# Value products of attentions 1 and 3 issued in two halves of 256 queries

**Profile.** How to read it: one execution, slowest core, us unless ns; L and a number is a source line. 1 busy time by engine, 2 the same in 40 slices (tenths; PEclk the granted TensorE clock), 3 DMA queues, 4 the chain that set the end, 5 groups by cost and what they waited for, 6 DMA issues and landing times. The chain is left out here.

```text
span 6654.2 us, 71572 instructions
## 1 busy us (share of the span) xinstructions
PE 5686.5 (85%) x26050; PEld 2007.0 (30%) x26050; DVE 3786.9 (57%) x5874; ACT 2749.1 (41%) x5228; POOL 1470.4 (22%) x708
## 2 busy tenths in 40 slices
PE   6979999996979999659898988976769999978777
PEld 2323343342323333222222222222322333323333
DVE  4557777773447777118888878861228777730000
ACT  2333333332216666305565655651115666651111
POOL 0014333340005666200000000000005666650000
PEclk8989999998979999878999999997878999999999
DMA  2232333332113232120000000002123223210000
GB/s 97 98 124 84 89 99 88 86 94 84 55 51 77 63 66 54 61 70 16 18 17 15 18 18 15 17 9 76 57 76 73 59 57 66 53 61 29 19 23 21
DMA packets 447451, 373.74 MB, mean 56 GB/s; under 512 B 160511, under 2 KB 351844, under 8 KB 446424
## 3 DMA queue, kind: packets, MB, share of 16 engines
q1 hardware_dynamic: 447088, 369.12, 20.8%
HBM read 233.49 MB, written 135.01 MB: 55 GB/s over the span
## 5 line engine op out<-in xcount | busy, mean ns | idle before, releaser
L2174 DVE TENSOR_REDUCE att_part<-att_scores 128x1 f32<-128x423 f32 (+1 forms) x2304 | 1190.6, 579 | 426.2 <-PE att_scores L2021 424.8
L2138 ACT ACTIVATE att_prob<-att_scores 128x512 f32<-128x512 f32 (+1 forms) x1920 | 993.9, 601 | 549.6 <-PE att_scores L2033 549.2
L1690 ACT ACTIVATE att_prob<-att_scores 128x512 f32<-128x512 f32 (+1 forms) x1664 | 868.5, 601 | 537.3 <-PE att_scores L1614 534.9
L2157 POOL TENSOR_TENSOR att_acc<-att_acc,att_prob 128x1024 f32<-128x1024 f32 (+1 forms) x416 | 984.4, 2366 | 442.1 <-ACT att_prob L2138 440.1
L1763 DVE TENSOR_REDUCE att_part<-att_scores 128x1 f32<-128x401 f32 (+1 forms) x2048 | 1013.7, 565 | 81.8 <-PE att_scores L1596 73.8
L2021 PE MATMUL att_scores<-att_k,att_q 97*128 97x423 f16 (+1 forms) x2304 | 817.1, 358 | 84.1 <-DMA att_q<-in_c_q 60.1
L1596 PE MATMUL att_scores<-att_k,att_q 127*128 127x401 f16 (+1 forms) x2048 | 667.7, 348 | 99.0 <-DVE att_part L1763 49.9
L2033 PE MATMUL att_scores<-att_q,att_k 98*128 98x512 f16 (+1 forms) x1920 | 722.3, 383 | 13.6 <-ACT att_prob L2138 13.4
L2157 POOL TENSOR_TENSOR att_acc<-att_prob 128x1024 f32<-128x1024 f32 x32 | 75.7, 2364 | 2932.4 <-ACT att_prob L2138 2932.4
L1614 PE MATMUL att_scores<-att_q,att_k 128*128 128x512 f16 (+1 forms) x1664 | 618.3, 386 | 101.6 <-issue 61.0
L1264 POOL TENSOR_TENSOR scan_z<-scan_r,scan_states 128x512 f32<-128x512 f32 x256 | 410.1, 1602 | 1106.5 <-DVE scan_states L1297 1090.2
(11 more groups left out here) (300 smaller groups left out, 6634.6 us busy)
## 6 DMA issues: line engine op xcount, KB each, us to landing
v<-scan_val SPq DMA_DIRECT2D x96, 256.0 KB, 2.3
att_v<-v SPq DMA_DIRECT2D x32, 768.0 KB
mix_plane<-in_mask SPq DMA_DIRECT2D x16, 800.5 KB, 6.7
att_k<-k1hi SPq DMA_DIRECT2D x32, 400.2 KB
att_k<-k3hi SPq DMA_DIRECT2D x32, 400.2 KB
scan_x<-in_ctx_t SPq DMA_DIRECT2D x12, 1024.0 KB, 8.8
att_spread<-recips SPq DMA_DIRECT2D x32, 256.0 KB
o<-att_out SPq DMA_DIRECT2D x32, 256.0 KB, 2.1
```

The source lines that it names most:

```text
L1690: nc.scalar.activation(prob[g % NP][0:kw, h, :], src[0:kw, n % RING2, :], ACT.Exp).then_inc(exped, 1)
L2138: nc.scalar.activation(prob[g % NP][0:kw(kt), h, :], scores2[0:kw(kt), n % RING2, :], ACT.Exp).then_inc(exped, 1)
L2157: nc.gpsimd.tensor_tensor(acc[s % 2][0:kw(kt)], so_far[0:kw(kt), 0:PH, :], prob[g % NP][0:kw(kt), 0:PH, :], ALU.add).then_inc(padded, 1)
L2174: nc.vector.reduce_max(part[q % 2][:, hc, piece:piece + 1], scores1[:, bank["piece", p], 0:PIECE], AX.X).then_inc(reduced, 1)
```

**Timings so far.**

| what | before |
|---|---|
| time, median of 3 runs (lowest to highest) | 6652.05 us (6651.62 to 6652.78) |
| time of the profiled execution | 6655.87 us |
| its span in the trace | 6654.2 us |
| TensorE matmuls busy, of the span | 85% |
| VectorE busy | 57% |
| ScalarE busy | 41% |
| GpSimd busy | 22% |
| granted TensorE clock, 5100 to 5500 us (attention 3) | 1.00 |

**Reference program.**

```python
scores = jnp.einsum('bhtd,bhsd->bhts', Q, K) * scale
scores = jnp.where(mask, scores, -jnp.inf)
attn = jax.nn.softmax(scores, axis=-1)
out = jnp.einsum('bhts,bhsd->bhtd', attn, V)
```

**Patch.** The value products of a tile are issued in two calls, each for 256 of the 512 queries. The first comes after the second shifted product of the current tile and the piece that may follow it, the second where all of them were. The bank is started by the first half of the first tile and stopped by the second half of the last one; the semaphore `mixdone` is raised after the second half. In the last two rounds, which have no shifted products, both halves follow one another.

```diff
-                def mix(s, kt):
+                def mix(s, kt, half):
                     g = s * NT + kt
-                    if kt == 0:
+                    if kt == 0 and half == 0:
                         pe.wait_ge(vloaded[s % 2], 16 * VLOADS * (s // 2 + 1))
                         if s:
                             pe.wait_ge(sumsout, s)
                     pe.wait_ge(exped, (g + 1) * QUAD)
+                    queries = slice(half * T // 2, (half + 1) * T // 2)
                     for h in range(QUAD):
-                        ins = nc.tensor.matmul(sums[32 * h:32 * h + 32, :], V[s % 2][0:kw(kt), kt, 32 * h:32 * h + 32],
-                                               prob[g % NP][0:kw(kt), h, :], start=kt == 0, stop=kt == NT - 1,
+                        ins = nc.tensor.matmul(sums[32 * h:32 * h + 32, queries], V[s % 2][0:kw(kt), kt, 32 * h:32 * h + 32],
+                                               prob[g % NP][0:kw(kt), h, queries], start=kt == 0 and half == 0,
+                                               stop=kt == NT - 1 and half == 1,
                                                tile_position=(0, 32 * h))
-                    ins.then_inc(mixdone, 1)
+                    if half:
+                        ins.then_inc(mixdone, 1)
...
                             if issued < pieces_by(g):
                                 next(one)
                                 issued += 1
+                            if h == 1 and g >= LAG:
+                                mix(*divmod(g - LAG, NT), 0)
                     if g >= LAG:
                         ms, mk = divmod(g - LAG, NT)
-                        mix(ms, mk)
+                        if g >= G:
+                            mix(ms, mk, 0)
+                        mix(ms, mk, 1)
                         if mk % 2 or mk == NT - 1:
                             count(ms, mk)
```

**Outcome.** The kernel now needs 0.82% more time.

| what | before | changed |
|---|---|---|
| time, median | 6652.41 us (6651.62 to 6653.36, 4 runs) | 6709.01 us (6695.69 to 6714.95, 4 runs) |
| ratio to before | | 1.0082, 95% interval 1.0069 to 1.0096 |
| span of the profiled execution | 6654.2 us | 6706.7 us |

A forecast was written before the change was run, and what follows sets the result against it. The prediction took TensorE's instruction stream to bound attentions 1 and 3. From 6652 us it added 106 for a second visit per tile and took off 20 for filled waits: 6738 us, range 6685 to 6790.

The forecast's parts named there:

- TensorE bounds both attentions: Attentions 1 and 3: TensorE's instruction stream sets the pace, idle only 13.1 us ahead of score pieces in 800 of attention 3.
- 106 us for the additional passage, 0.22 us in each of 480 tiles: Value products of attentions 1 and 3: two visits take 1.32 us per tile instead of 1.10, 106 us more.
- 20 us given back, at most some 27: TensorE's waits for score banks in both attentions: the inserted half fills part, 20 us taken, at most some 27.
- Faster, if the passages cost nothing within the stream: Rival: entering and leaving hide behind bank waits, all waits go, about 6625 us; chance of faster by over 0.2% 0.11.

**Why the prediction was right or wrong.**

The prediction said 6738 us, 6685 to 6790, slower with a chance of 0.81. The kernel took 6709.01 us against 6652.41, slower by 0.8%.

**Main cause.** TensorE sets the pace in attentions 1 and 3, and each tile's value products now make it change from the full array to its four column groups and back (a passage each way) twice instead of once. That put some 112 us on its stream, and filled waits gave back only some 51. A pair of passages costs about 0.20 to 0.22 us at full clock: a half followed by a score product holds TensorE 0.57 us, one followed by further column-group work 0.46 us, and entering takes 0.09 us. With both halves issued side by side, so that the shorter matmuls stay and the additional passage goes, the kernel took 6638.87 us against 6650.9 before, and the value products' stretches were within 2.8 us of before. With the value products whole but moved away from the counting products, so that every second tile has the additional passage and none an additional matmul, it took 6693.54 us. With four quarters, three additional pairs of passages, it took 6942.39 us. So the passages are the loss, and not the halves. A passage changes the column groups and the element type (fp16 to fp32) together; which of the two costs was not separated.

**TensorE bounds both attentions.** This held. ScalarE waited for it as long after the change as before (250.2 and 245.2 us in 800), and each tile became longer by what TensorE was given more.

**106 us for the additional passage, 0.22 us in each of 480 tiles.** This held within some us. The timeline of the changed kernel has the 1.32 us per tile, for 1.10 us before, that was worked out ahead. Summed from start to start over both attentions, the value products took 69 us longer and entering them the second time 480 x 0.09 = 43 us, 112 us together, 0.23 us a tile: two halves issued apart take 2 x 0.456 = 0.91 us ahead of such work where the whole takes 0.88, which is the rest beside the passages.

**20 us given back, at most some 27.** This is the step that failed. The attentions grew by 61.3 us, so about 112 - 61 = 51 us came back, two and a half times the term and twice its bound. With 51 in its place the sum would have been 6652 + 106 - 51 = 6707 us; the stated range was wide enough to hold the measured time all the same. The bound was read from the idle column, 13.1 us in 800. That column begins where a matmul's listed duration ends, and the listed 0.34 us of a piece reach 0.16 us beyond the next possible start. Measured from start to start the waits of before were 21.2 us in 600 of attention 1 and 21.8 us in 800 of attention 3, and 0.0 and 3.2 us after. The largest, in attention 3, were one of 1.07 us per step, where VectorE's normalising multiply stands ahead of the reductions that free the score banks; after the change 0.15 us of it were left.

A part lies in the end of each attention, which the prediction left out. Here the idle column did show it, in the page before:

```profile
L2033 PE MATMUL att_scores<-att_q,att_k 98*128 98x512 f16 (+1 forms) x1920 | 722.3, 383 | 13.6 <-ACT att_prob L2138 13.4
```

When the first-pass pieces have run out, TensorE waited for ScalarE's exponentials ahead of each tile's fourth shifted product. The timeline of the kernel before in attention 1:

```profile
2705.61 1.07 PE L2044 MATMUL att_sums<-att_prob,att_v 128*32 128x512 f32 x8
2706.61 0.82 PE L2033 MATMUL att_scores<-att_q,att_k 98*128 98x512 f16 x3
2707.77 0.39 PE L2033 MATMUL att_scores<-att_q,att_k 98*128 98x512 f16 x1 [0.34 <-ACT att_prob L2138]
2708.09 1.06 PE L2044 MATMUL att_sums<-att_prob,att_v 128*32 128x512 f32 x8
```

and of the changed kernel:

```profile
2729.02 0.64 PE L2045 MATMUL att_sums<-att_prob,att_v 128*32 128x256 f32 x8
...
2730.13 0.64 PE L2045 MATMUL att_sums<-att_prob,att_v 128*32 128x256 f32 x8
...
2731.24 0.64 PE L2045 MATMUL att_sums<-att_prob,att_v 128*32 128x256 f32 x8
```

Such a tile went from 2.48 us (2705.61 to 2708.09) to 2.22 us (2729.02 to 2731.24), second visit included. There, where TensorE does wait, the change is a gain; from the last piece to the last value product attention 1 took 56.3 us before and 52.1 after, attention 3 68.0 and 62.7: 9.5 us in all. From start to start, the waits in the two ends were 19 us before and none after, and ahead of the ends 40 us before and 3 after. Counted in this way 56 us went, 5 more than the growth of the attentions leaves.

**Faster, if the passages cost nothing within the stream.** The prediction gave this some 6625 us. It did not happen. Leaving cost 0.11 us behind every half and every quarter that a score product followed. The other half of that way, that nearly all waits go, came true: the kernel was saved 51 us and still lost.

**What to carry to other kernels.**

On an engine that sets the pace, price what is inserted by the kind of its neighbours: here a step between fp16 products on the full array and fp32 products on the column groups cost about 0.1 us each way however little stood between, so work on the same groups belongs together. Read TensorE's waits from start to start and not from the idle column, because listed durations overlap the next instruction and hide short waits; here the column ahead of the pieces showed 10.0 + 13.1 us in the two stretches where the starts show 21.2 + 21.8. An insertion that fills waits pays where there are waits (the end of each attention, the tile behind the normalising multiply), and costs in the other tiles, so it should be made only there; such a kernel was not run.

**What the runs showed that was not expected.**

The stretch between attention 1's last value product and attention 2's first, the same code in every kernel, came out near 300 or near 310 us. The rows are of the kernel before and of the one with the halves side by side; columns are those of the row of stretches above. Kernel before, 310.2 us from 2726.1 to the first value product of attention 2 at 3036.3:

```profile
2726.00:3033.00 307.00, 169.45 (x342) 64.45 (x335) 63.08 (x89) 25.27 (x40) 0.00 (x0) 0.69 0.21 69
```

Halves side by side, 297.4 us from 2723.7 to 3021.1:

```profile
2724.00:3031.00 307.00, 169.16 (x413) 63.87 (x407) 76.30 (x115) 35.19 (x58) 0.00 (x0) 0.75 0.22 70
```

TensorE is busy only about half of it, and the granted clock, a mean over stretches at 2.4 and at 1.2 GHz, is 0.69 or 0.75. The changed kernel took 300.8 us there (0.73), the one with value and counting products together in the middle 296.6 (0.75), the one with whole value products in the middle 309.8 (0.69) and the one with quarters 310.2 (0.68). So 13 us of a difference can come from a stage that no change touched. The profiled execution with the halves side by side is 20.9 us shorter than that of before (6633.4 and 6654.2 us); 12.8 us of it are here, and the rest is in other stretches that the change didn't touch (5 us between attentions 2 and 3, 4 ahead of attention 1).

The mean clock of whole runs points the same way. Of the 17 runs of the kernel before, 15 had a clock of 0.922 to 0.925 and took 6646.37 to 6657.46 us, and two had 0.927 and took 6638.98 and 6639.33. With the halves side by side six of ten runs had 0.927 and took 6636.64 to 6640.11 us, and the one with 0.924 took 6648.01. At the same clock the two kernels are within some 3 us, so most of the ratio of 0.9985 is no gain of the halves. Why that order meets the higher clock in nearly all of its runs stays open.
